# Tridiagonal eigensolver kernel: place of the grid reciprocal on VectorE, and the chosen pivots selected by TensorE

## The chip, the cores and the metric

One Trainium2 chip, all 8 cores, each with its own 16 of the 128 batches. The metric is the device time in microseconds of the slowest core. Engines are named TensorE (PE), VectorE (DVE), ScalarE (ACT), GpSimd (POOL) and SyncE (SP). "L1228" is line 1228 of the kernel before.

## The reference, cut to what matters

```python
h = relu(layernorm(x))
deg = A.sum(0) + A.sum(1) - diag(A)
L_norm = d_inv_sqrt[:, None] * (diag(deg) - A) * d_inv_sqrt[None, :]   # 128 x 128
_, U = eigh(L_norm)
out = U @ (relu((U.T @ h) @ W1 + b1) @ W2 + b2)        # per batch of 128 x 128
x = x + out
h = relu(layernorm(x))
x = x + gnn_with_lstms(h, adj, ...)                    # two graph layers, LSTMs over windows of 1 to 4
```

The expensive part is `eigh` of one 128 x 128 symmetric matrix, which every core computes for itself. Its steps are serial: tridiagonal form by Householder reflections, eigenvalues by counting negative pivots (Sturm sequences), eigenvectors by a twisted factorisation, then refinements.

## The kernel before, in words

Every engine has its instruction list written out by hand, in order, with semaphores between the engines; there is no scheduler. `then(...)` issues an instruction and waits for its end, `stt` is a scalar_tensor_tensor of VectorE.

**The tridiagonal loop**, `for k in range(STEPS)` with STEPS = 126, runs on all engines at once. In step k, w = k + 1 and the columns w to 127 are active. VectorE: inv_sigma (L1298), beta, den, tau (L1306), q_col, the sum m_col (L1312), then the next x, `x_cols[(k + 1) % 2]`. Then k_col from TensorE's product av, B (needs GpSimd's `tx`), tu (needs ScalarE's `pab`), the grid step, and the update of A, which gives `a_ready`. TensorE: a row product with x, two products with A, one with V, and between them matmuls of constant operands that only keep it busy (`keep_warm`, `warm_plan`). ScalarE: square root for sigma, copies and scalings. GpSimd: V (waits for `beta_ready`), ab (waits for `a_ready`), tx (waits for `tau_ready`), then `grid_row(k - GRID_LAG)` with GRID_LAG = 5, and at times a piece of other set-up.

**The grid** counts pivots for 16 trial eigenvalues per partition while the tridiagonal form is still being made. `grid_row(j)` on GpSimd needs the reciprocal of pivot j - 1 and makes pivot j with two operations (L445, L447), then gives `grid_pivot`. `grid_step(k)` on VectorE waits for pivot j = k - 5 and takes its reciprocal (L1228), and in every eighth step counts eight rows of pivots. So GpSimd and VectorE handle the same j in the same step k.

**The passes.** After the loop two passes (`count_negative`) with 10 shifts per eigenvalue run from both ends of the matrix to the middle on VectorE, 63 steps each of two reciprocals and two stt; the pivots stay in `pivots` (128 rows x 10 shifts = 1280 columns). ScalarE sums the signs of the outer 52 rows from either side (`early_signs_of`, L652), GpSimd turns the sums into limits, VectorE counts the rest and builds `chosen`, ten flags of which one is 1.

**The choice and the twisted steps.** GpSimd then clamps all 1280 columns (L516), multiplies by the flags (L517) and adds the ten shifts up, 18 additions (L522), into the inner parts of q_fwd and q_bwd; `pivots_chosen` tells VectorE. Meanwhile VectorE computes `d_less_lam` (L1449) and 64 steps of the outer parts (L1454 to L1461), then clamps them (L1468) and, after `pivots_chosen`, reads the inner parts (L1470). TensorE has 24 filling matmuls queued for the end of these steps.

Of the kernel before, what the change touches and what calls it, by code (L numbers as in the profile page):

```python
# [21 lines left out]
ALU = mybir.AluOpType  # L22
# [3 lines left out]
N = 128  # L26
# [101 lines left out]
def build_program(nc, x, adj, W1, b1, W2, b2, Wg0, bg0, Wg1, bg1, Wih, Whh, bih, bhh, out):  # L128
    with ExitStack() as ctx:
        def sb(name, shape):  # L130
            return ctx.enter_context(nc.sbuf_tensor(name, shape, F32))

        def sem(name):
            return ctx.enter_context(nc.semaphore(name))
# [91 lines left out]
        sign_sums, count_limits = sb("sign_sums", [N, 2 * SHIFTS]), sb("count_limits", [N, SHIFTS])  # L226
        sign_scratch, neg_shifts = sb("sign_scratch", [N, 2 * SHIFTS * (HALF - LATE)]), sb("neg_shifts", [N, SHIFTS])
# [42 lines left out]
        degree_psum, degree_ready, degree_root = sem("degree_psum"), sem("degree_ready"), sem("degree_root")  # L270
        inv_root_ready, inv_root_row = sem("inv_root_ready"), sem("inv_root_row")
        half_lap_ready, half_lap_T = sem("half_lap_ready"), sem("half_lap_T")
# [19 lines left out]
        neg_shifts_ready, early_signs = sem("neg_shifts_ready"), sem("early_signs")  # L292
        radius_ready, radius_row = sem("radius_ready"), sem("radius_row")
# [67 lines left out]
        def _(gp):  # L361
# [146 lines left out]

            for ps in range(LOCAL_PASSES):
                gp.wait_ge(early_signs, 2 * SHIFTS * (ps + 1))  # L510
                then_pool(pool.tensor_tensor(sign_sums[:, 0:SHIFTS], sign_sums[:, 0:SHIFTS], sign_sums[:, SHIFTS:2 * SHIFTS], ALU.add))
                then_pool(pool.tensor_scalar(sign_sums[:, 0:SHIFTS], sign_sums[:, 0:SHIFTS], 0.5, LATE - HALF + 0.0, ALU.mult, ALU.add))
                pool.tensor_scalar(count_limits[:, :], sign_sums[:, 0:SHIFTS], row_index, None, ALU.add).then_inc(early_counted, 1)

            gp.wait_ge(chosen_ready, 1)
            then_pool(pool.tensor_scalar(pivots, pivots, HUGE, -HUGE, ALU.min, ALU.max))  # L516
            then_pool(pool.tensor_tensor(pivots_v, pivots_v, chosen.unsqueeze(1).to_broadcast([N, N, SHIFTS]), ALU.mult))  # L517
            inner = ((q_fwd, slice(0, HALF - 1)), (q_bwd, slice(HALF + 1, N)))
            for i in range(1, SHIFTS):
                for q_, rows_ in inner:  # L520
                    first = pivots_v[:, rows_, 0] if i == 1 else q_[:, rows_]
                    then_pool(pool.tensor_tensor(q_[:, rows_], first, pivots_v[:, rows_, i], ALU.add))  # L522
            pool.tensor_copy(sign_tmp[:, 59:60], q_fwd[:, 0:1]).then_inc(pivots_chosen, 1)
# [32 lines left out]
        def _(act):  # L556
            A_ = nc.scalar

            act.wait_ge(degree_ready, 1)
# [145 lines left out]
            early_signs_of(1)  # L705
            act.wait_ge(y_norm2, 1)
# [97 lines left out]
        def _(pe):  # L804
# [15 lines left out]
            mm(bank[0][:, 0:1], adj_s[:, :], ones[:, 0:1]).then_inc(degree_psum, 1)  # L820
            keep_warm(*[CW] * 8)
            pe.wait_ge(inv_root_ready, 1)
            mm(p_row, small[:, 6:7].to_broadcast([N, N]), ident[:, 0:N]).then_inc(inv_root_row, 1)
            keep_warm(*[CW] * 3)
            pe.wait_ge(half_lap_ready, 1)
            T.transpose(p_x, B, ident[:, 0:N]).then_inc(half_lap_T, 1)
# [293 lines left out]
        def _(dve):  # L1120
# [9 lines left out]
            def c(i):  # L1130
                return small[:, i:i + 1]
# [10 lines left out]
            dve.wait_ge(degree_psum, 1)  # L1142
# [7 lines left out]
            D.tensor_scalar(c(3), c(2), 1.0, None, ALU.add).then_inc(degree_ready, 1)  # L1150
# [7 lines left out]
            D.tensor_tensor(c(6), c(9), c(1), ALU.mult).then_inc(inv_root_ready, 1)  # L1158
# [3 lines left out]
            dve.wait_ge(inv_root_row, 1)  # L1162
            then(D.tensor_tensor(Z, scratch, p_row, ALU.mult))
            dve.wait_ge(inv_root_ready, 1)
            D.tensor_scalar(B, Z, c(6), 0.5, ALU.mult, ALU.mult).then_inc(half_lap_ready, 1)
            dve.wait_ge(half_lap_T, 1)
            dve.wait_ge(half_lap_ready, 1)
# [124 lines left out]
            for k in range(STEPS):  # L1292
# [22 lines left out]
                stt(x_cols[(k + 1) % 2], q_col, m_col, y_scaled, ALU.mult, ALU.subtract).then_inc(x_ready, 1)  # L1315
                dve.wait_ge(av_psum, k + 1)
# [5 lines left out]
                grid_step(k)  # L1322
# [146 lines left out]
            dve.wait_ge(pivots_chosen, 1)  # L1469
# [235 lines left out]
```

## Time and profile before

| | us |
|---|---|
| median of 3 runs | 567.07 |
| lowest, highest | 561.60, 574.81 |
| profiled execution | 562.96 |
| its span, slowest core (core 0) | 561.1 |
| spans of the other cores | 554.9 to 557.8 |

A span runs from the first to the last instruction of a core. The profile's views used below are the page, the view of one source line, the chain of work that ended last, the timeline, and windows of time with busy times and the clock that TensorE was granted, as a share of full speed. The idle time in brackets of a row names what ended it. Matmul ends are modelled.

### The profile page before, as it was taken

What the parts mean: (1) busy time and instruction counts of PE and PEld (TensorE: products, weight loads), DVE (VectorE), ACT (ScalarE), POOL (GpSimd) and SP (SyncE); (2) the same over time, 40 slices, a digit from 0 to 9 for tenths busy, and PEclk for the clock granted to TensorE, in tenths of its full rate; (3) what the DMA queues carried; (4) which work ended last, traced back from release to release, by engine and by line L of the source; (5) the groups of instructions that cost most, each with busy time, mean ns of one, the idle gap of its engine ahead of it and who ended that gap; (6) DMA issues with size and microseconds to landing.
All of it is one profiled execution on the core that took longest, in us unless ns stands there. A gap on an engine that the chain in (4) does not pass through costs nothing.

```text
span 561.1 us, 11058 instructions; the slowest of 8 cores (554.9 to 561.1 us)
## 1 busy us (share of the span) xinstructions
PE 450.4 (80%) x2571; PEld 278.4 (50%) x2571; DVE 471.3 (84%) x2884; ACT 333.4 (59%) x1357; POOL 229.9 (41%) x847
## 2 busy tenths in 40 slices
PE   8998988999999999999994730770038999999996
PEld 4555555766666555555552620260014656445564
DVE  5999999799988888888888999997997583876665
ACT  3887766578887777777772417753001246876653
POOL 4477766566677777767776100004304000000000
PEclk9999999699999999999997775755559999999999
DMA  5300000000000000000000000000000000000002
GB/s 162 90 1 2 2 1 3 0 2 2 1 2 2 1 2 2 1 3 2 2 1 2 1 0 1 2 1 1 1 1 0 2 1 0 1 0 2 0 1 75
DMA packets 6105, 5.24 MB, mean 9 GB/s; under 512 B 244, under 2 KB 5016, under 8 KB 6040
## 3 DMA queue, kind: packets, MB, share of 16 engines
q1 hardware_dynamic: 6040, 4.54, 2.9%
q8 instruction: 20, 0.33, 0.3%
q14 instruction: 45, 0.37, 0.2%
HBM read 3.49 MB, written 1.05 MB: 8 GB/s over the span
## 4 chain that ended last, share of the span: by engine, by line
DVE 40%; PE 27%; POOL 19%; issue 8%; ACT 4%; POOLq 0%; DVEq 0%; ACTq 0%
PE bank L808 27%; DVE work L1134 13%; POOL work L458 6%; POOL grid_next_part L445 5%; DVE grid_recip L1228 5%; DVE step_cols L1134 5%; POOL late_cols L463 4%; POOL grid_pivots L447 3%; DVE work L1298 2%; DVE work L1398 1%; DVE work L1400 1%; DVE work L1456 1%; DVE work L1312 1%; ACT normal_turned L696 1%; ACT sign_scratch L652 1%
## 5 line engine op out<-in xcount | busy, mean ns | idle before, releaser
L808 PE MATMUL bank<-ones,warm_weights 128*128 128x512 f16 (+2 forms) x734 | 214.7, 368 | 39.6 <-DVE work L1134 38.5
L808 PE MATMUL bank<-work 128*128 128x1 f32 (+46 forms) x672 | 126.8, 285 | 15.2 <-DVE work L1134 8.0
L808 PEld LDWEIGHTS bank<-work 128*128 128x128 f32 x672 | 98.1, 194 | 72.4 <-DVE work L1134 48.8
L808 PEld LDWEIGHTS bank<-ones,warm_weights 128*128 128x128 f16 x734 | 84.0, 129 | 55.8 <-issue 45.0
L1134 DVE SCALAR_TENSOR_TENSOR work<-work 128x10 f32<-128x10 f32 (+6 forms) x421 | 90.1, 252 | 11.0 <-ACT work L786 10.5
L622 ACT ACTIVATE step_cols<-bank,ident_tiny,step_cols 128x1 f32<-128x1 f32 x126 | 44.3, 351 | 12.5 <-PE bank L808 0.7
L619 ACT ACTIVATE step_cols<-below,work 128x1 f32<-128x1 f32 x126 | 37.1, 294 | 23.6 <-DVE work L1298 20.1
L808 PE MATMUL bank<-H,split_weights 128*128 128x256 f16 (+2 forms) x198 | 47.6, 396 | 0.0
L777 ACT ACTIVATE work<-bank,bias_cols,sign_tmp 128x256 f32<-128x256 f32 (+2 forms) x66 | 37.0, 630 | 14.3 <-PE bank L808 14.0
L445 POOL TENSOR_SCALAR grid_next_part<-grid_recip,work 128x16 f32<-128x16 f32 x120 | 42.8, 356 | 0.1
L458 POOL TENSOR_SCALAR work<-ident,work 128x1 f32<-128x1 f32 x63 | 23.2, 368 | 47.5 <-DVE work L1134 47.3
L626 ACT ACTIVATE normal_turned<-work 128x126 f32<-128x126 f32 (+62 forms) x126 | 42.4, 337 | 0.0
L1228 DVE RECIPROCAL grid_recip<-grid_pivots 128x16 f32<-128x16 f32 x121 | 30.6, 253 | 12.6 <-POOL grid_pivots L447 8.1
L613 ACT ACTIVATE step_cols<-bank 128x1 f32<-128x1 f32 x126 | 21.5, 170 | 29.2 <-PE bank L808 28.8
L624 ACT ACTIVATE step_cols<-bank,late_cols 128x1 f32<-128x1 f32 x126 | 32.9, 261 | 9.5 <-POOL late_cols L460 1.0
L458 POOL TENSOR_SCALAR work<-ident,work,ident_x_odd 128x1 f32<-128x1 f32 x63 | 23.2, 368 | 35.5 <-DVE work L1134 35.4
L808 PEld LDWEIGHTS bank<-ident_x_odd,work 128*128 128x128 f32 x126 | 19.1, 191 | 33.4 <-DVE work L1134 33.1
L463 POOL TENSOR_SCALAR late_cols<-work 128x1 f32<-128x1 f32 x126 | 34.7, 276 | 0.4 <-issue 0.4
L460 POOL TENSOR_SCALAR late_cols<-work 128x1 f32<-128x1 f32 x126 | 34.9, 277 | 0.0
L1134 DVE SCALAR_TENSOR_TENSOR work<-bank,late_cols,work 128x126 f32<-128x126 f32 (+62 forms) x126 | 34.3, 272 | 0.0
L628 ACT ACTIVATE p_betas<-bank,work 128x1 f32<-128x1 f32 x126 | 31.9, 253 | 0.8 <-DVE work L1134 0.2
L808 PEld LDWEIGHTS bank<-H,split_weights 128*128 128x128 f16 x198 | 20.6, 105 | 23.0 <-issue 1.0
(359 smaller groups left out, 1008.8 us busy)
## 6 DMA issues: line engine op xcount, KB each, us to landing
X<-in_x_dram SPq DMA_DIRECT2D x2, 512.0 KB, 8.5
out_dram<-X SPq DMA_DIRECT2D x4, 256.0 KB, 2.4
w<-in_L_gnn_W_dram SPq DMA_DIRECT2D x2, 64.0 KB
wg<-in_L_gnn_Wg_dram SPq DMA_DIRECT2D x2, 64.0 KB
adj_s<-in_adj_dram SPq DMA_DIRECT2D x1, 64.0 KB, 1.9
bias_rows<-in_L_gnn_b_dram SPq DMA_DIRECT2D x2, 0.5 KB
bias_rows<-in_L_gnn_bg_dram SPq DMA_DIRECT2D x2, 0.5 KB
bias_rows<-in_L_gnn_bih_dram SPq DMA_DIRECT2D x1, 8.0 KB
```

Of the source, the lines that this page charges most:

```text
L445: then_pool(pool.tensor_scalar(grid_next_part[:, :], grid_recip[:, :], neg_e2[:, j - 1:j], d_row[:, j:j + 1], ALU.mult, ALU.add))
L458: pool.tensor_scalar(V[:, k:k + 1], ident[:, w:w + 1], beta, x_cols[k % 2], ALU.mult, ALU.add).then_inc(v_ready, 1)
L460: pool.tensor_scalar(ab, A[:, w:w + 1], beta, None, ALU.mult).then_inc(ab_ready, 1)
L463: pool.tensor_scalar(tx, V[:, k:k + 1], tau, None, ALU.mult).then_inc(tx_ready, 1)
L619: A_.activation(inv_below, below[:, w:w + 1], ACT.Copy, scale=inv_sigmas[:, k:k + 1]).then_inc(inv_below_ready, 1)
L622: A_.activation(y_scaled, bank[2][:, 0:1], ACT.Identity, bias=ident_tiny[:, w + 1:w + 2], scale=inv_below).then_inc(x_parts, 1)
L624: A_.activation(pab, bank[2][:, 0:1], ACT.Identity, bias=ab).then_inc(tu_parts, 1)
L626: A_.activation(x_row_tau[:, w + 1:N], x_row[:, w + 1:N], ACT.Copy, scale=taus[:, k:k + 1]).then_inc(update_parts, 1)
L777: A_.activation(unit(gate_slot[a][gi], z), unit(bank[4 * a + gi], z), GATE_FUNC[gi], bias=bias_cols[:, c:c + 1], scale=1.0 if p == 1 else ...
L808: return T.matmul(dst, lhsT, rhs, start=kw.get("start", True), stop=kw.get("stop", True))
L1134: return D.scalar_tensor_tensor(dst, in0, scalar, in1, op0, op1)
L1228: D.reciprocal(grid_recip[:, :], grid_pivots[:, j * GRID:(j + 1) * GRID]).then_inc(grid_recip_ready, 1)
```

## The change

In the tridiagonal loop of VectorE `grid_step(k)` is issued right behind the next x, ahead of k_col, B and tu. The choice of pivots moves: GpSimd clamps the pivots in place in pieces of 13 rows (130 columns) during the last pass, and 24 rows (240 columns) after `chosen_ready`; ScalarE makes ten diagonal matrices of the flags and TensorE multiplies them with the pivots of each shift, adding in PSUM; ScalarE copies the result out. ScalarE's sign sums of the last pass wait for the eight early clamps. Six semaphores of the set-up become two, with the same waits.

```diff
--- before.py
+++ after.py
@@ -54,6 +54,7 @@
 OUTER = 8
 LATE = 12
 LOCAL_PASSES = 2
+CLAMP_ROWS = 13
 HALF = N // 2
@@ -224,6 +225,7 @@
         rest2, flips = E, LU
         late_flags, zero_flags = flag_tile[:, 0:LATE * SHIFTS], flag_tile[:, LATE * SHIFTS:2 * LATE * SHIFTS]
         sign_sums, count_limits = sb("sign_sums", [N, 2 * SHIFTS]), sb("count_limits", [N, SHIFTS])
+        chosen_diag = sb("chosen_diag", [N, SHIFTS * N])
         sign_scratch, neg_shifts = sb("sign_scratch", [N, 2 * SHIFTS * (HALF - LATE)]), sb("neg_shifts", [N, SHIFTS])
         levels = [level_masks[:, i * N:(i + 1) * N] for i in range(LEVELS)]
@@ -290,6 +290,7 @@
         ln_var_ready, ln_std_ready, ln_scales, ln1_done = sem("ln_var_ready"), sem("ln_std_ready"), sem("ln_scales"), sem("ln1_done")
         low_psum = sem("low_psum")
         neg_shifts_ready, early_signs = sem("neg_shifts_ready"), sem("early_signs")
+        pivots_clamped = sem("pivots_clamped")
         radius_ready, radius_row = sem("radius_ready"), sem("radius_row")
         grid_above_ready, index_ready = sem("grid_above_ready"), sem("index_ready")
         first_diag_copied, tail_shifted = sem("first_diag_copied"), sem("tail_shifted")
@@ -506,21 +507,24 @@
             then_pool(pool.memset(ratio_up[:, 0:1], 0.0))
             then_pool(pool.memset(ratio_down[:, N - 1:N], 0.0))
+            def clamp_rows(first, end):
+                rows_ = pivots[:, first * SHIFTS:end * SHIFTS]
+                pool.tensor_scalar(rows_, rows_, HUGE, -HUGE, ALU.min, ALU.max).then_inc(pivots_clamped, 1)
+
             for ps in range(LOCAL_PASSES):
+                if ps == LOCAL_PASSES - 1:
+                    for row in range(CLAMP_ROWS, HALF - LATE + 1, CLAMP_ROWS):
+                        gp.wait_ge(fwd_pivot, ps * HALF + row + 1)
+                        clamp_rows(row - CLAMP_ROWS, row)
+                        gp.wait_ge(bwd_pivot, ps * HALF + row + 1)
+                        clamp_rows(N - row, N - row + CLAMP_ROWS)
                 gp.wait_ge(early_signs, 2 * SHIFTS * (ps + 1))
                 then_pool(pool.tensor_tensor(sign_sums[:, 0:SHIFTS], sign_sums[:, 0:SHIFTS], sign_sums[:, SHIFTS:2 * SHIFTS], ALU.add))
                 then_pool(pool.tensor_scalar(sign_sums[:, 0:SHIFTS], sign_sums[:, 0:SHIFTS], 0.5, LATE - HALF + 0.0, ALU.mult, ALU.add))
                 pool.tensor_scalar(count_limits[:, :], sign_sums[:, 0:SHIFTS], row_index, None, ALU.add).then_inc(early_counted, 1)
             gp.wait_ge(chosen_ready, 1)
-            then_pool(pool.tensor_scalar(pivots, pivots, HUGE, -HUGE, ALU.min, ALU.max))
-            then_pool(pool.tensor_tensor(pivots_v, pivots_v, chosen.unsqueeze(1).to_broadcast([N, N, SHIFTS]), ALU.mult))
-            inner = ((q_fwd, slice(0, HALF - 1)), (q_bwd, slice(HALF + 1, N)))
-            for i in range(1, SHIFTS):
-                for q_, rows_ in inner:
-                    first = pivots_v[:, rows_, 0] if i == 1 else q_[:, rows_]
-                    then_pool(pool.tensor_tensor(q_[:, rows_], first, pivots_v[:, rows_, i], ALU.add))
-            pool.tensor_copy(sign_tmp[:, 59:60], q_fwd[:, 0:1]).then_inc(pivots_chosen, 1)
+            clamp_rows(HALF - LATE, HALF + LATE)
             gp.wait_ge(y_ready, 1)
@@ -556,7 +560,7 @@
         def _(act):
             A_ = nc.scalar
-            act.wait_ge(degree_ready, 1)
+            act.wait_ge(laplacian_step, 1)
             A_.activation(small[:, 4:5], small[:, 3:4], ACT.Sqrt).then_inc(degree_root, 1)
             act.wait_ge(consts, 19)
@@ -645,6 +649,8 @@
             def early_signs_of(ps):
                 for half, (rows_, pivot) in enumerate(((slice(0, HALF - LATE), fwd_pivot), (slice(HALF + LATE, N), bwd_pivot))):
                     act.wait_ge(pivot, ps * HALF + HALF - LATE)
+                    if ps == LOCAL_PASSES - 1:
+                        act.wait_ge(pivots_clamped, 2 * (HALF - LATE) // CLAMP_ROWS)
                     if half == 0 and ps > 0:
                         act.wait_ge(early_counted, ps)
                     for i in range(SHIFTS):
@@ -703,6 +709,13 @@
                     A_.copy(H[:, bass.ds(it * (2 * CW) + i * CW, CW)], bank[6 + i][:, :]).then_inc(fed_ready, 1)
             early_signs_of(1)
+            act.wait_ge(chosen_ready, 1)
+            for i in range(SHIFTS):
+                A_.activation(chosen_diag[:, i * N:(i + 1) * N], ident[:, 0:N], ACT.Copy,
+                              scale=chosen[:, i:i + 1]).then_inc(chosen_ready, 1)
+            act.wait_ge(pivots_chosen, 1)
+            A_.copy(q_fwd[:, 0:HALF - 1], bank[3][:, 0:HALF - 1]).then_inc(pivots_chosen, 1)
+            A_.copy(q_bwd[:, HALF + 1:N], bank[3][:, HALF + 1:N]).then_inc(pivots_chosen, 1)
             act.wait_ge(y_norm2, 1)
             A_.activation(small[:, 31:32], small[:, 29:30], ACT.Sqrt).then_inc(y_norm, 1)
             act.wait_ge(y_turned, 1)
@@ -941,6 +954,13 @@
             pivots0 = LOCAL_PASSES * HALF
+            pe.wait_ge(pivots_clamped, 2 * (HALF - LATE) // CLAMP_ROWS + 1)
+            for i in range(SHIFTS):
+                pe.wait_ge(chosen_ready, i + 2)
+                last = mm(bank[3][:, 0:N], chosen_diag[:, i * N:(i + 1) * N], pivots_v[:, :, i],
+                          start=i == 0, stop=i == SHIFTS - 1)
+            last.then_inc(pivots_chosen, 1)
+
             pe.wait_ge(fed_ready, CHUNKS)
             pe.wait_ge(fwd_pivot, pivots0 + HALF - 6)
             keep_warm(*[CW] * 8)
@@ -1313,13 +1333,13 @@
                                        ALU.mult, ALU.add, m_col).then_inc(x_parts, 1)
                 dve.wait_ge(x_parts, 3 * (k + 1))
                 stt(x_cols[(k + 1) % 2], q_col, m_col, y_scaled, ALU.mult, ALU.subtract).then_inc(x_ready, 1)
+                grid_step(k)
                 dve.wait_ge(av_psum, k + 1)
                 stt(k_col, p_av[:, w:w + 1], beta, m_col, ALU.mult, ALU.add).then_inc(tu_parts, 1)
                 dve.wait_ge(tx_ready, k + 1)
                 stt(B[:, w + 1:N], p_av[:, w + 1:N], tx, A[:, w + 1:N], ALU.mult, ALU.subtract).then_inc(update_parts, 1)
                 dve.wait_ge(tu_parts, 2 * (k + 1))
                 stt(tu, tx, k_col, pab, ALU.mult, ALU.subtract).then_inc(update_parts, 1)
-                grid_step(k)
                 dve.wait_ge(update_parts, 3 * (k + 1))
                 stt(A[:, w + 1:N], x_row_tau[:, w + 1:N], tu, B[:, w + 1:N], ALU.mult, ALU.subtract).then_inc(a_ready, 1)
                 radius_setup(k, 1)
@@ -1466,7 +1486,7 @@
             q_outer, twist = q_both[:, HALF:N + HALF], x_diag
             q_done = ops(D.tensor_scalar(q_outer, q_outer, HUGE, -HUGE, ALU.min, ALU.max))
-            dve.wait_ge(pivots_chosen, 1)
+            dve.wait_ge(pivots_chosen, 3)
             ops(D.reciprocal(r_fwd[:, 0:HALF - 1], q_fwd[:, 0:HALF - 1]))
             after(q_done)
             sum_done = ops(D.tensor_tensor(scratch, q_fwd, q_bwd, ALU.add))
```

## Rows read from the trace of the kernel before

**Rows 1.** One source line, L1228, and who ended idle time before it (us, times).

```profile
L1228 DVE RECIPROCAL grid_recip<-grid_pivots x121: 239/253/255, 24.2 to 298.5; 128x16 f32<-128x16 f32 x121
...
  POOL grid_pivots L447: 8.1, 44
```

**Rows 2.** Chain of work from 200 us: start, length, engine and what.

```profile
199.99 0.25 DVE grid_recip L1228
...
200.58 0.37 POOL work L458
...
201.45 0.36 POOL grid_next_part L445
...
201.89 0.23 POOL grid_pivots L447
...
202.15 0.25 DVE grid_recip L1228
```

**Rows 3.** Timeline of the same step, VectorE: start us, us, engine, line, operation.

```profile
201.35 0.22 DVE L1134 SCALAR_TENSOR_TENSOR ident_x_odd<-step_cols,m_row 128x1 f32<-128x1 f32 x1
...
201.49 0.21 DVE L1134 SCALAR_TENSOR_TENSOR step_cols<-bank,work,m_row 128x1 f32<-128x1 f32 x1
201.61 0.26 DVE L1134 SCALAR_TENSOR_TENSOR work<-bank,late_cols,work 128x46 f32<-128x46 f32 x1
...
201.79 0.21 DVE L1134 SCALAR_TENSOR_TENSOR step_cols<-late_cols,step_cols 128x1 f32<-128x1 f32 x1
...
202.31 0.17 DVE L1134 SCALAR_TENSOR_TENSOR work<-normal_turned,step_cols,work 128x46 f32<-128x46 f32 x1
```

**Rows 4.** Timeline, VectorE, step 3, before the grid: B, tu, update.

```profile
19.25 0.34 DVE L1134 SCALAR_TENSOR_TENSOR work<-bank,late_cols,work 128x123 f32<-128x123 f32 x1
19.51 0.21 DVE L1134 SCALAR_TENSOR_TENSOR step_cols<-late_cols,step_cols 128x1 f32<-128x1 f32 x1
19.75 0.35 DVE L1134 SCALAR_TENSOR_TENSOR work<-normal_turned,step_cols,work 128x123 f32<-128x123 f32 x1
```

**Rows 5.** Windows: length, PE PEld DVE ACT POOL busy, PEclk; cores 0 (three), 1.

```profile
98.00:101.00 3.00, 2.20 (x14) 1.37 (x13) 2.70 (x20) 1.75 (x10) 1.74 (x8) 1.00 0.00 0
102.00:108.00 6.00, 6.00 (x26) 4.70 (x26) 4.34 (x28) 3.24 (x16) 2.82 (x12) 0.50 0.00 0
200.00:204.00 4.00, 3.87 (x26) 2.39 (x25) 3.64 (x28) 3.15 (x16) 2.98 (x11) 1.00 0.00 2
...
98.00:101.00 3.00, 2.27 (x15) 1.47 (x14) 2.80 (x20) 1.81 (x10) 1.75 (x7) 1.00 0.00 0
```

**Rows 6.** Timeline, core 0 at the low clock: products of two steps, VectorE's wait.

```profile
104.45 1.10 PE L808 MATMUL bank<-work 128*128 128x1 f32 x4
...
107.66 0.53 PE L808 MATMUL bank<-ident_x_odd,work 128*128 128x1 f32 x2
...
107.64 0.16 DVE L1298 RECIPROCAL work<-step_cols 128x1 f32<-128x1 f32 x1 [0.48 <-ACT step_cols L613]
```

**Rows 7.** Timeline, the choice of pivots and the twisted steps.

```profile
386.40 1.25 POOL L516 TENSOR_SCALAR work<-work 128x1280 f32<-128x1280 f32 x1 [1.22 <-DVE small L1442]
...
386.41 1.32 DVE L1449 TENSOR_SCALAR work<-work,small 128x128 f32<-128x128 f32 x1
...
387.96 2.65 DVE L1134 SCALAR_TENSOR_TENSOR work<-work 128x1 f32<-128x1 f32 x2
...
390.73 0.34 DVE L1134 SCALAR_TENSOR_TENSOR work<-work 128x1 f32<-128x1 f32 x2
...
419.86 0.23 DVE L1468 TENSOR_SCALAR work<-work 128x128 f32<-128x128 f32 x1
```

**Rows 8.** Timeline, end of the last pass: TensorE, ScalarE, VectorE.

```profile
375.74 2.32 PE L808 MATMUL bank<-w,normal_turned 128*128 128x128 f32 x10
...
378.58 0.29 ACT L652 ACTIVATE sign_scratch<-work 128x52 f32<-128x52 f32 x1
...
379.81 0.36 DVE L1134 SCALAR_TENSOR_TENSOR work<-work 128x10 f32<-128x10 f32 x2
```

More of the change, by code:

```diff
@@ L269, in build_program @@
         stored, consts, warm_consts = sem("stored"), sem("consts"), sem("warm_consts")
-        degree_psum, degree_ready, degree_root = sem("degree_psum"), sem("degree_ready"), sem("degree_root")
-        inv_root_ready, inv_root_row = sem("inv_root_ready"), sem("inv_root_row")
-        half_lap_ready, half_lap_T = sem("half_lap_ready"), sem("half_lap_T")
+        laplacian_psum, laplacian_step, degree_root = sem("laplacian_psum"), sem("laplacian_step"), sem("degree_root")
         setup_pe, setup_step = sem("setup_pe"), sem("setup_step")
@@ L819, in _ @@
             pe.wait_ge(consts, 10)
-            mm(bank[0][:, 0:1], adj_s[:, :], ones[:, 0:1]).then_inc(degree_psum, 1)
+            mm(bank[0][:, 0:1], adj_s[:, :], ones[:, 0:1]).then_inc(laplacian_psum, 1)
             keep_warm(*[CW] * 8)
-            pe.wait_ge(inv_root_ready, 1)
-            mm(p_row, small[:, 6:7].to_broadcast([N, N]), ident[:, 0:N]).then_inc(inv_root_row, 1)
+            pe.wait_ge(laplacian_step, 2)
+            mm(p_row, small[:, 6:7].to_broadcast([N, N]), ident[:, 0:N]).then_inc(laplacian_psum, 1)
             keep_warm(*[CW] * 3)
-            pe.wait_ge(half_lap_ready, 1)
-            T.transpose(p_x, B, ident[:, 0:N]).then_inc(half_lap_T, 1)
+            pe.wait_ge(laplacian_step, 3)
+            T.transpose(p_x, B, ident[:, 0:N]).then_inc(laplacian_psum, 1)
             keep_warm(*[CW] * 5)
@@ L1141, in _ @@
             dve.wait_ge(consts, 10)
-            dve.wait_ge(degree_psum, 1)
+            dve.wait_ge(laplacian_psum, 1)
             then(D.tensor_reduce(c(0), adj_s[:, :], AX_X, ALU.add))
@@ L1149, in _ @@
             then(stt(c(2), c(1), -1.0, c(0), ALU.mult, ALU.add))
-            D.tensor_scalar(c(3), c(2), 1.0, None, ALU.add).then_inc(degree_ready, 1)
+            D.tensor_scalar(c(3), c(2), 1.0, None, ALU.add).then_inc(laplacian_step, 1)
             dve.wait_ge(degree_root, 1)
@@ L1157, in _ @@
             then(stt(c(9), c(8), 1.5, c(5), ALU.add, ALU.mult))
-            D.tensor_tensor(c(6), c(9), c(1), ALU.mult).then_inc(inv_root_ready, 1)
+            D.tensor_tensor(c(6), c(9), c(1), ALU.mult).then_inc(laplacian_step, 1)
             then(stt(scratch, ident[:, 0:N], c(0), adj_s[:, :], ALU.mult, ALU.subtract))
-            dve.wait_ge(inv_root_row, 1)
+            dve.wait_ge(laplacian_psum, 2)
             then(D.tensor_tensor(Z, scratch, p_row, ALU.mult))
[L1164 to L1167, printed above, removed]
+            dve.wait_ge(laplacian_step, 2)
+            D.tensor_scalar(B, Z, c(6), 0.5, ALU.mult, ALU.mult).then_inc(laplacian_step, 1)
+            dve.wait_ge(laplacian_psum, 3)
+            dve.wait_ge(laplacian_step, 3)
             then(D.tensor_tensor(lap, B, p_x, ALU.add))
```

## The prediction

> **What bounds the kernel now.** Of the page I took only the span, 561.1 us, which stands in the table above: its shares of busy time are means over unlike stages. So I went to the two stages that the change edits. The view of one source line shows the grid reciprocal (L1228) once in each of 121 steps of the tridiagonal loop, from 24.2 to 298.5 us [rows 1]. This loop is half of the kernel, at (298.5 - 24.2) / 120 = 2.29 us a step, and 44 of these reciprocals are shown waiting 8.1 us for GpSimd's pivot.
>
> Then I followed the chain of work at 200 us [rows 2]. The reader is to see a ring: grid reciprocal on VectorE (199.99), then, by way of the A update, inv_sigma and beta of the next step, GpSimd's V (200.58) and behind it in its queue ab, tx, grid part (L445, 201.45), pivot (L447, 201.89 to 202.12), and again the grid reciprocal at 202.15, 2.16 us after the last one. TensorE is not in the ring. GpSimd's five operations, started by beta, end last. The reciprocal stands in the ring only because VectorE works in order: the update of A does not read it.
>
> The timeline shows how much slack the rest has [rows 3]. The next x is issued at 201.35, k_col at 201.49, B at 201.61, tu at 201.79. With tu done, at about 202.00, the update of A has all it needs, but VectorE stands until the pivot, takes the reciprocal at 202.15 and issues the update at 202.31.
>
> **Part 1, the reciprocal moved up.** VectorE will wait for pivot j right behind x, with k_col, B and tu queued behind the wait, and with A, on which TensorE and GpSimd wait, behind them. Does the pivot come earlier? In step k GpSimd makes pivot j = k - 5 behind V, ab and tx of the same step. Its grid part reads a reciprocal that was done at 200.24 and starts at 201.45 [rows 2]: GpSimd's own queue holds it, not VectorE. The change leaves that queue alone. So the pivot keeps its distance from V (202.12 - 200.58 = 1.54 us), and the reciprocal still starts at 202.15. But three instructions that were finished before it now follow it.
>
> The new distance from reciprocal to update is put together from issue distances: 0.16 behind the reciprocal, 0.12 from k_col to B, 0.18 from B to tu [rows 2, 3], and then tu to the update, which waits for tu's end. For this term I need a place with nothing between the two: a step before the grid starts, 19.51 to 19.75, 0.24 [rows 4]. The update moves from 202.31 to 202.15 + 0.16 + 0.12 + 0.18 + 0.24 = 202.85, by 0.54 us. With 123 columns B to tu is 0.26 [rows 4]: 0.16 + 0.12 + 0.26 + 0.24 - 0.16 = 0.62. With few columns B shrinks, and the 0.18 goes towards the 0.12 between two one-column instructions: 0.48. Mean 0.55, and 121 x 0.55 = +67 us. The update opens the next ring (inv_sigma, beta, V), so nothing hides this. The path of x through TensorE and ScalarE only gains slack. The counts of the grid, one in eight steps, stay in VectorE's queue as before: 0.
>
> **What is late next: TensorE's clock.** TensorE's work per step is fixed and the step grows from 2.15 to 2.7 us. It is busy 3.87 of 4 us at 200 us; 0.97 x 2.15 / 2.7 = 0.77 would be left. What a lower share can do, core 0 shows once: with TensorE busy 2.20 of the 3 us from 98, the clock then fell from its high level (granted 1.00, 2.4 GHz) to the low one (0.50, 1.2 GHz), and all six microseconds from 102 are at 0.50, with TensorE busy in every one. Core 1 had 2.27 of 3 and kept the high level [rows 5]. At the low level two steps of core 0 are 107.66 - 104.45 = 3.21 us apart, because five filling matmuls stand between the products in TensorE's queue [rows 6]. That period doesn't add to the late update: there VectorE's next step (L1298, 107.64) waits 0.48 us for ScalarE's square root behind TensorE [rows 6], which swallows most of 0.54. So the bounds are: high level throughout, +67; low level throughout, 121 x (3.21 - 2.29) = +111. The share to be expected, 0.77, is nearer to the 0.73 of core 0's bad stretch than to today's 0.97. I expect the clock to fall repeatedly and to come back each time, since TensorE is then always busy, and take 0.4 of the way between the bounds: +85.
>
> The Trainium skill, page TensorE: Matmul & The Clock Gate, section A second HAM failure mode: psum-queue depth-cycling, tells of a clock that goes to and fro where TensorE idles briefly between groups of matmuls. Core 0's one episode agrees; that rule alone would give the price of the alternation, +85, where a clock untouched by short gaps would give +67.
>
> **Part 2, the chosen pivots.** Before, GpSimd clamps 1280 columns from 386.40 in 1.25 us, multiplies and adds them, beside VectorE's 64 twisted steps, whose end (419.86, the clamp of q_outer) comes far behind it [rows 7]. Its length is hidden; removing it is worth nothing in itself. But VectorE is held beside it: d - lambda (L1449) takes 1.32 us, where a VectorE clamp of the same size takes 0.23, and the first pair of twisted updates takes 2.65 us where the next takes 0.34 [rows 7]. That gives back 1.09 + 2.31 = 3.4 us. The new work is hidden: ten scaled copies of 128 columns on ScalarE (52 columns take 0.29 [rows 8], so at most 0.7 each: 7 us), ten matmuls of 128x128 in f32 on TensorE (2.32 us at the low clock [rows 8]), two copies. From 386.4 this ends before 397 and is read at about 417: 20 us of cover, with ScalarE and TensorE otherwise idle.
>
> Against it: GpSimd clamps in nine pieces now, eight of 130 columns during pass 2 and one of 240 at the end. For VectorE they cost between nothing and their whole length; 130/1280 of 1.25 us is 0.13, a short GpSimd operation takes 0.22 (L447 [rows 2]), so at most 0.35 a piece and 3 us for nine. In rows 2 and 3 GpSimd works beside VectorE all the time with no instruction of VectorE stretched, so I take 0.4 us for all. The Trainium skill, page SBUF — State Buffer, section Who interferes with whom, says that a GpSimd instruction that reads SBUF and a VectorE instruction with two SBUF inputs exclude each other. The pair of 2.65 us agrees; by that rule the nine pieces would cost up to their full 3 us, and part 2 would be near 0. ScalarE's sign sums of pass 2 also wait for eight clamps. VectorE's last pair of the pass is at 379.81, and a step is no shorter than that pair, 0.36, so row 52 is there eleven steps earlier, by 375.9, and the last clamps by 376.6; ScalarE comes at 378.58, behind copies of its own [rows 8]: 2 us of cover. Were it gone, each microsecond of clamps would move the count of pass 2 by one. I take -3 us for part 2, between -3.4 and 0.
>
> **Part 3, semaphores of the set-up merged.** Same waits, same order: 0.
>
> **Sum.** The profiled execution took 562.96 us, its span and 1.9 us around it. 563 + 85 - 3 = 645. The three runs shown have a median of 567.07, 4 us above it; I lean a little towards it and forecast 647.
>
> **Rivals.** (a) The clock stays high: 563 + 67 - 3 = 627. For it: core 1 kept its clock with nearly core 0's share. Against: that stretch was 3 us long, here it is the whole loop. (b) The clock is low nearly throughout: 563 + 111 - 3 = 671. Against: it was high again on core 0 at 200 us with equal work queued. (c) The other side: the pivot is ready when VectorE comes for it. Then the reciprocal sits before k_col, everything behind it shifts by 0.16, and the update comes at 201.79 + 0.16 + 0.24 = 202.19 instead of 202.31: 121 x -0.12 = -15, in all 545. It needs the pivot 0.55 us earlier than now to break even (reciprocal at 202.31 - 0.70 = 201.61). Nothing shortens GpSimd's string; only if it runs faster without VectorE's k_col, B and tu beside it could some hundredths be won. (d) The move does nothing, since the wait is absorbed elsewhere, and only part 2 counts: 560. The ring of rows 2 speaks against it.
>
> **Chances.** Forecast (clock to and fro) 0.52; (a) 0.25; (b) 0.17; (c) 0.03; (d) 0.03. The range reaches from a little under (a), where 0.51 a step would give 622, to a little over (b), 676. Two per cent is about what a measurement of this kernel can tell from no change: faster 0.03, same 0.03, slower 0.94.
>
> **What would show it.** Right: a wait of 0.6 to 0.8 us for GpSimd's pivot behind x in each step, 80 us or more before L1228 in all; the update issued 0.7 us behind the reciprocal; steps of 2.7 us at the high clock and 3.2 at the low; stretches of granted clock 0.50 in the loop; L1449 under 0.5 us. Wrong: the pivot's end nearer to V than 1.54 us, a step that doesn't grow, granted clock 1.00 through the loop (then a), or sign sums of pass 2 waiting for GpSimd.

## Result and profile after

| | before | after |
|---|---|---|
| median of 4 runs, us | 570.64 | 647.95 |
| lowest, highest | 561.60, 574.81 | 647.18, 649.45 |
| profiled execution | 562.96 | 647.36 |
| its spans, eight cores | 554.9 to 561.1 | 641.5 to 645.6 |

The ratio is 1.149, with a 95% interval of 1.138 to 1.159: slower. The forecast was 647. A program here has a second, slower state that some executions fall in, so this ratio and those below take fast executions alone (of before they are 561.60 and 567.07 here), while the medians are over all.

First the page of after: its span, the granted clock in 40 slices of 16.1 us, and the two groups of VectorE with the largest new waits.

```profile
span 645.6 us, 11100 instructions; the slowest of 8 cores (641.5 to 645.6 us)
PEclk9999999799979867555555555557765899999998
L1248 DVE RECIPROCAL grid_recip<-grid_pivots 128x16 f32<-128x16 f32 x121 | 30.5, 252 | 41.3 <-POOL grid_pivots L448 36.5
L1332 DVE CUSTOM_DVE_ANT_0 work<-bank,work 128x127 f32<-128x127 f32 (+62 forms) x126 | 27.7, 220 | 19.8 <-PE bank L821 19.6
```

The grid reciprocal (L1228 before, L1248 now) waits 41.3 us, 36.5 of them for GpSimd's pivot; in [rows 1] it was 8.1. A second wait is new: VectorE's sum m_col (L1332) stands 19.6 us for TensorE.

**Where the time went.** Three marks cut both traces of core 0, the slowest in either: inv_sigma of step 5, inv_sigma of step 125, and the clamp of q_outer that ends the twisted steps. Between the first two lie 274.21 us before (22.39 to 296.60) and 359.93 after (22.36 to 382.29): +85.72. Between the last two lie 123.26 before (to 419.86 [rows 7]) and 119.81 after (to 502.10): -3.45. Together +82.27, and VectorE's last instruction ends 82.2 us later. The other 2 us lie behind it; 1.4 of them are the output, which took 3.8 us to land instead of 2.4.

**One step at the high clock.** VectorE's timeline of after; it is the counterpart of [rows 3].

```profile
196.18 0.22 DVE L1154 SCALAR_TENSOR_TENSOR work<-step_cols,m_row 128x1 f32<-128x1 f32 x1
196.98 0.25 DVE L1248 RECIPROCAL grid_recip<-grid_pivots 128x16 f32<-128x16 f32 x1 [0.57 <-POOL grid_pivots L448]
197.15 0.12 DVE L1154 SCALAR_TENSOR_TENSOR step_cols<-bank,work,m_row 128x1 f32<-128x1 f32 x1
197.19 0.27 DVE L1154 SCALAR_TENSOR_TENSOR work<-bank,late_cols,work 128x63 f32<-128x63 f32 x1
197.38 0.21 DVE L1154 SCALAR_TENSOR_TENSOR step_cols<-late_cols,step_cols 128x1 f32<-128x1 f32 x1
197.62 0.28 DVE L1154 SCALAR_TENSOR_TENSOR work<-normal_turned,step_cols,work 128x63 f32<-128x63 f32 x1
```

x is issued at 196.18. Then VectorE stands 0.57 us for the pivot, although k_col, B and tu could run, and the update follows the reciprocal by 197.62 - 196.98 = 0.64 us, where it followed by 0.16 in [rows 2, 3]. GpSimd's queue in the same step:

```profile
195.40 0.37 POOL L459 TENSOR_SCALAR work<-ident,work,ident_x_odd 128x1 f32<-128x1 f32 x1 [1.21 <-DVE work L1154]
195.75 0.27 POOL L461 TENSOR_SCALAR late_cols<-work 128x1 f32<-128x1 f32 x1
196.00 0.27 POOL L464 TENSOR_SCALAR late_cols<-work 128x1 f32<-128x1 f32 x1
196.26 0.38 POOL L446 TENSOR_SCALAR grid_next_part<-grid_recip,work 128x16 f32<-128x16 f32 x1
196.72 0.22 POOL L448 TENSOR_TENSOR grid_pivots<-grid_next_part,grid 128x16 f32<-128x16 f32 x1
```

From V (195.40) to the pivot's end (196.94) it is 1.54 us, as in [rows 2]. The ring is the old one, with three more instructions in it.

**The clock.** Windows of core 0 of after: a high stretch, a short fall, and the end of the loop. Columns: TensorE, its weight loads, VectorE, ScalarE, GpSimd (busy us and instructions), granted clock, DMA share, GB/s.

```profile
140.00:176.00 36.00, 26.62 (x182) 18.86 (x182) 27.77 (x185) 23.97 (x112) 20.22 (x76) 1.00 0.00 1
176.00:187.00 11.00, 10.36 (x43) 8.02 (x44) 7.63 (x48) 5.73 (x27) 4.47 (x17) 0.53 0.01 3
260.00:380.00 120.00, 120.00 (x503) 91.61 (x501) 82.39 (x548) 60.49 (x309) 58.98 (x219) 0.50 0.00 1
```

The reader is to see two things. With TensorE busy 26.62 of 36 us the clock was still at its high level (1.00, 2.4 GHz), and after a fall of some ten microseconds (176 to 187) it came back. From step 83 (about 252 us) it was at the low one (0.50, 1.2 GHz), and it stayed there to the end of the loop, with TensorE busy in every one of 120 us. The other seven cores went the same way: short falls first, then one that began at step 82 to 85 and lasted beyond the loop. Nearly half of the loop's loss lies there. Up to inv_sigma of step 84 (254.66; 208.84 before) after takes 232.30 us and before 186.45: +45.85 over 79 steps, 0.58 a step. The last 41 steps take 127.63 and 87.76: +39.87, 0.97 a step.

A step of that end, first VectorE and then TensorE. Its sum m_col waits for TensorE at 343.76, inv_sigma of the next step for ScalarE at 345.51, and the pivot is nearly there when VectorE comes for it: this row has no wait.

```profile
343.76 0.17 DVE L1332 CUSTOM_DVE_ANT_0 work<-bank,work 128x15 f32<-128x15 f32 x1 [0.38 <-PE bank L821]
344.32 0.25 DVE L1248 RECIPROCAL grid_recip<-grid_pivots 128x16 f32<-128x16 f32 x1
344.91 0.23 DVE L1154 SCALAR_TENSOR_TENSOR work<-normal_turned,step_cols,work 128x14 f32<-128x14 f32 x1
345.51 0.16 DVE L1318 RECIPROCAL work<-step_cols 128x1 f32<-128x1 f32 x1 [0.36 <-ACT step_cols L617]
```

```profile
342.04 1.01 PE L821 MATMUL bank<-ones,warm_weights 128*128 128x512 f16 x2
342.85 0.87 PE L821 MATMUL bank<-work 128*128 128x1 f32 x4
343.56 0.37 PE L821 MATMUL bank<-ones,warm_weights 128*128 128x256 f16 x1
343.73 0.45 PE L821 MATMUL bank<-work 128*128 128x15 f32 x2
344.02 1.01 PE L821 MATMUL bank<-ones,warm_weights 128*128 128x512 f16 x2
344.82 0.45 PE L821 MATMUL bank<-ident_x_odd 128*128 128x15 f32 x2
345.11 1.01 PE L821 MATMUL bank<-ones,warm_weights 128*128 128x512 f16 x2
```

TensorE's queue is full: the filling matmuls (warm_weights) stand between the products, and it is 345.11 - 342.04 = 3.07 us from one step to the next.

**The choice of pivots**, VectorE, ScalarE, TensorE and GpSimd of after, the counterpart of [rows 7].

```profile
470.97 0.17 DVE L1452 TENSOR_TENSOR work<-work,count_limits 128x10 f32<-128x10 f32 x1 [1.67 <-POOL count_limits L524]
472.10 0.45 DVE L1469 TENSOR_SCALAR work<-work,small 128x128 f32<-128x128 f32 x1
472.78 0.35 DVE L1154 SCALAR_TENSOR_TENSOR work<-work 128x1 f32<-128x1 f32 x2
...
463.78 0.58 ACT L709 COPY H<-bank 128x512 f32<-128x512 f32 x1 [0.95 <-PE bank L821]
464.26 0.30 ACT L658 ACTIVATE sign_scratch<-work 128x52 f32<-128x52 f32 x1
...
472.58 4.89 PE L821 MATMUL bank<-work,chosen_diag 128*128 128x128 f32 x20 [8.84 <-POOL work L512]
...
461.29 0.67 POOL L512 TENSOR_SCALAR work<-work 128x130 f32<-128x130 f32 x2 [6.32 <-DVE work L1154]
472.08 0.39 POOL L512 TENSOR_SCALAR work<-work 128x240 f32<-128x240 f32 x1 [1.22 <-DVE small L1462]
```

d - lambda takes 0.45 us instead of 1.32 and the first pair 0.35 instead of 2.65: 3.2 of the 3.45 us. From d - lambda to the clamp of q_outer it is 33.45 us before and 472.10 to 502.10 = 30.00 after. From the loop's end to d - lambda it is 89.81 in both (296.60 to 386.41, 382.29 to 472.10). That the two are equal is chance: on the eight cores this stretch is 86.9 to 89.8 before and 88.1 to 89.8 after, while the 33.45 and 30.00 are the same on every core within 0.02.

### The profile page after: what moved, and what is told of

It reads as the page before. It is cut to its first block, busy times and chain, and to the rows that moved or that the text cites. A ratio compares the mean times of both kernels' runs of the same rounds, so it can differ in the third digit from the quotient of the medians.

```text
span 645.6 us, 11100 instructions; the slowest of 8 cores (641.5 to 645.6 us)
## 1 busy us (share of the span) xinstructions
PE 514.1 (80%) x2591; PEld 346.2 (54%) x2591; DVE 486.5 (75%) x2884; ACT 337.2 (52%) x1369; POOL 220.3 (34%) x835
## 4 chain that ended last, share of the span: by engine, by line
PE 46%; DVE 30%; POOL 13%; issue 6%; ACT 4%; POOLq 0%; DVEq 0%; ACTq 0%
PE bank L821 46%; DVE work L1154 12%; POOL work L459 4%; POOL grid_next_part L446 4%; POOL late_cols L464 3%; DVE grid_recip L1248 3%; DVE step_cols L1154 2%; POOL grid_pivots L448 2%; DVE work L1418 1%; DVE work L1476 1%; DVE work L1420 1%; ACT normal_turned L702 1%; DVE work L1318 1%; ACT sign_scratch L658 1%; DVE work L1474 1%
## 5 line engine op out<-in xcount | busy, mean ns | idle before, releaser
L821 PE MATMUL bank<-ones,warm_weights 128*128 128x512 f16 (+2 forms) x734 | 264.5, 442 | 22.5 <-DVE work L1154 21.3
L821 PEld LDWEIGHTS bank<-work 128*128 128x128 f32 x672 | 135.5, 253 | 82.8 <-DVE work L1154 56.9
L821 PE MATMUL bank<-work 128*128 128x1 f32 (+46 forms) x672 | 142.9, 313 | 30.9 <-DVE work L1154 26.0
L821 PEld LDWEIGHTS bank<-ones,warm_weights 128*128 128x128 f16 x734 | 102.4, 155 | 38.8 <-issue 27.8
L1154 DVE SCALAR_TENSOR_TENSOR work<-work 128x10 f32<-128x10 f32 (+6 forms) x421 | 88.2, 247 | 11.0 <-ACT work L799 10.5
L1248 DVE RECIPROCAL grid_recip<-grid_pivots 128x16 f32<-128x16 f32 x121 | 30.5, 252 | 41.3 <-POOL grid_pivots L448 36.5
L821 PEld LDWEIGHTS bank<-ident_x_odd,work 128*128 128x128 f32 x126 | 28.1, 249 | 47.9 <-DVE work L1154 41.7
L821 PE MATMUL bank<-ident_x_odd,work 128*128 128x1 f32 x126 | 25.6, 273 | 24.1 <-DVE work L1154 24.1
L1332 DVE CUSTOM_DVE_ANT_0 work<-bank,work 128x127 f32<-128x127 f32 (+62 forms) x126 | 27.7, 220 | 19.8 <-PE bank L821 19.6
L1154 DVE SCALAR_TENSOR_TENSOR work<-normal_turned,step_cols,work 128x126 f32<-128x126 f32 (+62 forms) x126 | 35.9, 285 | 4.5
L821 PEld LDWEIGHTS bank<-ident_x_odd 128*128 128x128 f32 x126 | 28.2, 247 | 16.0 <-DVE ident_x_odd L1154 12.5
```

Source lines behind the costliest of these rows:

```text
L821: return T.matmul(dst, lhsT, rhs, start=kw.get("start", True), stop=kw.get("stop", True))
L1154: return D.scalar_tensor_tensor(dst, in0, scalar, in1, op0, op1)
L1248: D.reciprocal(grid_recip[:, :], grid_pivots[:, j * GRID:(j + 1) * GRID]).then_inc(grid_recip_ready, 1)
L1332: D.tensor_tensor_reduce(scratch[:, w:N], p_rowx[:, w:N], x_row[:, w:N], 1.0, 0.0, ALU.mult, ALU.add, m_col).then_inc(x_parts, 1)
```

## Experiments

The first four tell apart the move, the rest of the change, the length of the delay and the clock.

**e1: the move undone, the rest of the change kept.**

```diff
-                grid_step(k)
                 dve.wait_ge(av_psum, k + 1)
 ...
                 stt(tu, tx, k_col, pab, ALU.mult, ALU.subtract).then_inc(update_parts, 1)
+                grid_step(k)
```

> The changed kernel with the grid step back at its old place, behind tu; the chosen pivots stay on TensorE. My theory (part 1 costs about 86 us, part 2 gives about 3 us): about 3.4 us under the kernel before, ratio 0.994, the stretch from the last inv_sigma of the loop to the clamp of q_outer 119.8 us instead of 123.3, the loop as before. Rival (the slowing comes in part from the choice of pivots, by contention of GpSimd's pieces or by ScalarE's and TensorE's new work): above the kernel before, up to +3 us.

Measured 571.27 us beside 570.81 before: 1.005, 0.997 to 1.012. The 80 us are gone, so they belong to the move. The forecast 0.994 is not shown by the metric. The stretch that it was to come from is: from d - lambda to the clamp of q_outer it is 30.02 us here, on core 3. From the last inv_sigma to that clamp core 3 takes 120.92, where 119.8 was expected. Over the executions that the ratio is made of, the median span of a core is 555.65 us here and 557.9 before. What keeps the slowest core from showing it is probably the clock. In the profiled execution it fell at the end of the loop on two cores, and in each of the 13 executions some core had a mean clock under 0.90 (of before, in 14 of 17). Core 3 of e1, the slowest:

```profile
200.00:280.00 80.00, 76.87 (x489) 46.24 (x489) 69.74 (x529) 59.39 (x299) 57.89 (x216) 1.00 0.01 2
280.00:290.00 10.00, 10.00 (x44) 7.44 (x44) 6.79 (x48) 5.21 (x27) 5.45 (x21) 0.50 0.00 0
```

Its last 6 steps take about 3.07 us each instead of 2.08.

**e2: the kernel before with the move alone.**

```diff
+                grid_step(k)
                 dve.wait_ge(av_psum, k + 1)
 ...
                 stt(tu, tx, k_col, pab, ALU.mult, ALU.subtract).then_inc(update_parts, 1)
-                grid_step(k)
```

> The kernel before with nothing but the grid step moved up to right behind x. My theory: the whole slowing is here, +86 us, about 652 us and ratio 1.15, with the reciprocal starting 1.5 us behind GpSimd's V as before and the update of A about 0.7 us behind the reciprocal. Rival (the move and the pivots' choice slow each other): less than +60 us.

Measured 650.98: 1.150, 1.137 to 1.162. The loop takes 361.17 us, the update follows the reciprocal by 0.673 on average, and from d - lambda (again 1.32 us) to the clamp of q_outer it is 33.45, as before. The two parts don't touch each other.

**e3: the reciprocal half way, between B and tu.**

```diff
-                grid_step(k)
                 dve.wait_ge(av_psum, k + 1)
 ...
                 stt(B[:, w + 1:N], p_av[:, w + 1:N], tx, A[:, w + 1:N], ALU.mult, ALU.subtract).then_inc(update_parts, 1)
+                grid_step(k)
                 dve.wait_ge(tu_parts, 2 * (k + 1))
```

> The changed kernel with the grid step between B and tu, so that only tu follows it. My theory (each instruction queued behind the wait adds its issue distance, tu's being 0.16 + 0.24 less the 0.16 of today): the update comes 0.41 us behind the reciprocal, a step 0.25 us longer than in the kernel before at the high clock, 121 x 0.25 = +30 us, and less of the clock's fall, since TensorE keeps a busy share of about 0.87: 590 to 605 us. Rival (it is the clock that costs, and any longer step lets it fall for good): steps of 3.1 us at the low clock and over 630 us. Rival 2 (any place ahead of tu costs the same): about 648 us.

Measured 613.93: 1.086, 1.077 to 1.095, above the expected 590 to 605. The step's part came as worked out: update behind reciprocal 0.357 us, and steps at the high clock longer by 0.22 to 0.25. What missed is the clock. Windows of core 0, the fastest but one (597.4 us):

```profile
180.00:220.00 40.00, 34.38 (x215) 20.70 (x214) 33.32 (x231) 27.34 (x135) 25.44 (x94) 1.00 0.01 2
260.00:300.00 40.00, 38.19 (x183) 27.42 (x183) 28.99 (x199) 22.12 (x113) 21.96 (x83) 0.64 0.00 1
```

On core 5, which sets the end (612.1), it fell near step 87 and stayed low to the end of the loop. The other seven cores had the same fall at steps 95 to 103.

**e4: the changed kernel with one more 512-column filling matmul a step.** In `warm_plan`, which gives the columns of the filling:

```diff
-        return (512,), (256,), (512, 512)
+        return (512, 512), (256,), (512, 512)
 ...
-        return (512,), (512, 256), (512, 512)
+        return (512, 512), (512, 256), (512, 512)
 ...
-        return (512, 128), (256,), (512, 512)
-    return (512, 512), (256,), (512, 512)
+        return (512, 512, 128), (256,), (512, 512)
+    return (512, 512, 512), (256,), (512, 512)
```

> The changed kernel with one more 128x512 filling matmul behind the row product of each step, 0.21 us at the high clock, in a stretch where TensorE would wait for the update of A. It computes the same. My theory (0.55 us a step are the wait's, the rest of the 86 us is the low clock): the clock stays high in most of the loop, steps of 2.72 us, 625 to 632 us. Rival a (the clock has no part, the step is 3.1 us long for another reason in the second half of the loop): 648 us or more. Rival b (the clock falls in spite of it): steps of 3.5 us where it is low, over 660 us.

Measured 637.57: 1.127, 1.118 to 1.137. It beats the changed kernel's 647.95, but lies above the expected range. Core 6 had the highest mean clock, 0.912, and has a span of 622.1: 67.2 over the fastest core of before (554.9), some 70 without the gain of part 2. Its clock was high until step 123, and from inv_sigma of step 5 to that of step 125 it takes 338.9 us; the median core of before takes 270.8. These 68 us are the price of the move with the clock nearly intact; what the extra matmul adds is in it. Core 2 took longest, 635.3 us:

```profile
260.00:300.00 40.00, 34.12 (x210) 19.98 (x210) 29.22 (x210) 24.00 (x120) 23.46 (x87) 1.00 0.01 2
340.00:380.00 40.00, 39.16 (x157) 27.68 (x157) 23.13 (x160) 17.19 (x88) 19.33 (x74) 0.50 0.00 1
```

It was high until about step 110 and then low to the end of the loop, at 3.5 us a step, since one more matmul stands in the queue. No core of e4 fell between step 4 and step 110, where every core of the changed kernel fell four to six times. So here more filling made falls rarer and each of them dearer.

**e5: the changed kernel without any filling in the loop.** The result is the same. All returns of `warm_plan` become one:

```diff
+    return (), (), ()
```

> The changed kernel with all filling matmuls of the tridiagonal loop left out; it computes the same. TensorE's clock should be low through the whole loop. My theory (a low clock costs the changed kernel only by the filling matmuls that stand in TensorE's queue; the ring pivot, reciprocal, k_col, B, tu, update needs nothing fast of TensorE): steps of 2.7 to 2.85 us at the low clock, the loop 335 us, in all 620 to 632 us. Rival (the products themselves at the low clock make the steps 3.1 us long, filling or not): 648 us or more.

Measured 627.72: 1.116, 1.109 to 1.122, inside the expected range. Windows of core 0:

```profile
40.00:100.00 60.00, 47.77 (x165) 37.73 (x164) 47.68 (x287) 37.62 (x171) 34.41 (x131) 0.50 0.00 1
200.00:300.00 100.00, 80.19 (x299) 68.51 (x298) 77.56 (x519) 61.14 (x300) 56.73 (x211) 0.50 0.00 1
```

At the low clock from end to end it is 20 us faster than with the filling: narrow steps take 2.6 us, not 3.07. In the changed kernel the filling that is meant to hold the clock costs more than it brings.

**e8: the same without filling, with the move undone.** The edit of e1, and

```diff
+    return (), (), ()
```

> The kernel of e1_undo_move (grid step at its old place, pivots chosen on TensorE) without the filling matmuls of the tridiagonal loop; it computes the same, with TensorE's clock low through the loop. It asks what the filling is worth where the move is not made. Theory (the ring through GpSimd bounds the step at any clock, as long as TensorE's queue is short): steps of 2.2 to 2.35 us, the loop 5 to 15 us longer than with a high clock, 570 to 585 us. Rival (with the old order the products of x, A and V at the low clock are on the path at once): steps over 2.5 us, over 600 us. Rival 2 (filling is of no use at all): under 562 us.

Measured 595.59: 1.054, 1.044 to 1.063, above the expected 570 to 585 and under its rival's 600, so neither holds; narrow steps take 2.34 us. Filling thus gains some 28 us in the old order (the ratios are 1.054 and 1.005, of about 565 us), in which TensorE is nearly always busy and the clock mostly holds, and loses 647.95 - 627.72 = 20 in the new one. On the median core of the traces, whose clock does not fall in the old order, the gain in the loop is 308.4 - 270.8 = 38 us. And the move costs 627.7 - 595.6 = 32 us here. Why not 67? One step of e8, VectorE on core 4:

```profile
226.50 0.25 DVE L1242 RECIPROCAL grid_recip<-grid_pivots 128x16 f32<-128x16 f32 x1
226.66 0.22 DVE L1148 SCALAR_TENSOR_TENSOR work<-normal_turned,step_cols,work 128x46 f32<-128x46 f32 x1
227.03 0.16 DVE L1312 RECIPROCAL work<-step_cols 128x1 f32<-128x1 f32 x1 [0.15 <-ACT step_cols L611]
```

The reciprocal no longer waits for GpSimd; inv_sigma waits for ScalarE behind TensorE. None of the 121 grid reciprocals of e8 waited for the pivot on core 4, where the changed kernel waits 41.3 us. At the low clock TensorE's products set part of the step, and a late update lies beside them.

**e6: one more step of lag for VectorE's grid.** It takes pivot k - 6 in step k, which GpSimd made a step earlier, and the last one after the loop. The place of the line is that of the changed kernel.

```diff
-                j = k - GRID_LAG
+                j = k - GRID_LAG - 1
 ...
+            grid_step(STEPS)
```

> The changed kernel, but VectorE takes in step k the reciprocal of pivot k - 6 while GpSimd still makes pivot k - 5, so the pivot is a whole step old when VectorE comes for it behind x; one reciprocal more follows the loop. It computes the same. My theory (the loss comes from waiting in front of k_col for a pivot made in the same step): no wait for GpSimd is left, the update comes about 1.9 us behind inv_sigma instead of 2.05 in the kernel before, steps of about 2.05 us in the narrow half, and since they are shorter the clock stays high: 545 to 560 us, under the kernel before. Rival (the place itself is bad: a reciprocal of 16 columns ahead of k_col delays tu and the update by 0.17 us each step, and the shorter steps run into TensorE's filling matmuls): 568 us or more.

Measured 557.11 beside 567.86: 0.990, 0.984 to 0.995. It beats the changed kernel by 14%, and the kernel before by 1%, less than the 2% from which a difference counts as one here. The groups of waits of core 0 between 150 and 280 us (who waited for whom; us, times, longest), with no line for L1248 among them:

```profile
PEld bank L821 <- DVE work L1154: 30.4, 74, 0.7
POOL grid_next_part L446 <- DVE grid_recip L1248: 24.3, 60, 0.6
```

and its timeline of VectorE:

```profile
203.68 0.22 DVE L1154 SCALAR_TENSOR_TENSOR ident_x_odd<-step_cols,m_row 128x1 f32<-128x1 f32 x1
203.81 0.25 DVE L1248 RECIPROCAL grid_recip<-grid_pivots 128x16 f32<-128x16 f32 x1
203.98 0.13 DVE L1154 SCALAR_TENSOR_TENSOR step_cols<-bank,work,m_row 128x1 f32<-128x1 f32 x1
```

x, reciprocal and k_col follow each other by 0.13 and 0.17 us. The wait has turned round, GpSimd waits for VectorE, and the chain of work around 200 us runs through VectorE alone. The clock stays at 1.00 through the loop. It is the wait in the middle of an in-order queue that costs, not the place itself.

The place gains little by itself, though. From inv_sigma of step 5 to that of step 125 e6 takes 270.0 us on its median core, and before 270.8: wide steps are a little longer, narrow ones shorter. The ratio is worth some 6 us, of which the choice of pivots can give 3.4 and the loop 0.8. The clock can have a part in the rest: in e6's six executions no core had a mean clock under 0.90, while in 8 of 11 of before some core had. That was not tested, and the lag at the old place was not run either, so what the place adds to the lag stays open.

**e7: e6 with less filling** in steps 60 and up, to see whether the filling lies on the path in e6 or holds the clock.

```diff
-    return (512, 512), (256,), (512, 512)
+    return (512, 256), (256,), (512, 512)
```

> As e6_lag_6, with the second filling matmul behind the row product cut from 512 to 256 columns from step 60 on. Theory: if in e6_lag_6 the products with A wait behind the filling, this is up to 0.1 us a step shorter, 6 us in all. Rival: the clock falls more often and for good in the last steps, 5 to 15 us more than e6_lag_6 on the slowest core.

Measured 578.48: 1.024, 1.015 to 1.033; 21 us lost against e6. Core 5:

```profile
214.00:234.00 20.00, 18.87 (x122) 11.86 (x122) 18.62 (x133) 14.96 (x74) 14.41 (x54) 1.00 0.00 1
240.00:260.00 20.00, 20.00 (x92) 15.48 (x91) 14.46 (x99) 11.41 (x56) 10.54 (x39) 0.50 0.00 1
```

Before the fall, at 234 us, the steps are those of e6, mostly 2.0 to 2.3 us; from step 97 they take 2.85 to 2.93. My theory fell and its rival holds in kind, with 21 us where it said 5 to 15: the filling costs no time on the path there, it holds the clock. All eight cores fell, at steps 93 to 120.

## Why the prediction was right, and where it was wrong

**Part 1, the term of 67 us: right in mechanism and size.** The pivot keeps its distance from V (1.54 us in the step shown). The update follows the reciprocal by 0.673 us on average where 0.70 was forecast, the small rest because k_col runs 0.04 ahead of B after a wait and not 0.12 [rows 3]. From step 5 to step 36, at the high clock in both kernels, a step grew by (93.96 - 76.45) / 31 = 0.56 us; the forecast was 0.55 on average. e2 gives the whole loss to this line, and core 6 of e4 gives 68 us for it in the loop with the clock nearly untouched.

**The clock's term: right in total, wrong in its course.** "+85" came out as +85.72, of which 0.56 x 120 = 67 are the step's and some 18 the clock's, as forecast. But "to fall repeatedly and to come back each time, since TensorE is then always busy" failed at its second half. Up to step 83 it held: four short falls on core 0, near 119, 177, 218 and 231 us, of up to 14 us each. From step 83 on the clock did not come back, with TensorE busy throughout; e2, e3, e4 and e7 show the same on all eight cores, and e1 on two at its very end. The step that failed is the choice of 0.4 of the way by the share of 0.77: from 20 to 120 us TensorE was busy 72.47 us and the granted clock was 0.99. Two errors met, falls that cost next to nothing in the first two thirds (45.85 - 79 x 0.56 = 1.6 us) and one that lasted 42 steps at the end, which holds 41 x (0.97 - 0.56) = 17 of the clock's 18 us. That the sum was hit is luck. The low-clock step of 3.21 us, taken from wide steps [rows 6], was 3.06 to 3.21 from step 84 on and 3.2 to 3.4 in the short falls. The rule of the Trainium skill (TensorE: Matmul & The Clock Gate, section A second HAM failure mode: psum-queue depth-cycling) is borne out by the short falls only: by alternation alone the last third would not lie at 0.50.

**The wait before L1248: wrong in size.** "80 us or more" was forecast and 41.3 measured. Two things failed in it: the size of one wait, and the counting of every step's wait at high-clock values. A single wait is 0.57 us at 196 us, where 0.6 to 0.8 was forecast. Core 6 of e4, at the high clock for nearly all of the loop, waits 66.1 us in all before this line, so 80 was too much even there. In the low steps the wait is nearly nil: there m_col waits 19.6 us for TensorE and inv_sigma 18.7 us for ScalarE, so x itself comes late and the pivot is ready. The prediction did say that the waits at the low clock take the late update's place; it did not carry that into its check.

**Part 2: right, -3.45 for a forecast of -3.** The equal stretches ahead of d - lambda are chance, as said above; what part 2 gave is the 33.45 to 30.00 behind it, the same on every core. The stall of d - lambda and of the first pair went as worked out, but for 0.45 instead of 0.23 us in d - lambda, beside which the last clamp (472.08) runs. The eight early pieces came at 0.4 us, which is what was taken for all nine: from the first reciprocal of the last pass (433.36) to its last step's (466.65) VectorE takes 33.29 us, where the same stretch took 32.87 before (346.69 to 379.56). On core 0 even this isn't paid, since VectorE waits 1.67 us for the count's limits (3.07 before), and those come behind ScalarE's copies and sign sums. On four cores of before that wait is under 0.05 us; there nothing covers the 0.4. The rows of after with a pair of updates beside a clamp show how small it is:

```profile
454.27 0.21 DVE L1418 RECIPROCAL work<-work 128x10 f32<-128x10 f32 x1
454.40 0.21 DVE L1420 RECIPROCAL work<-work 128x10 f32<-128x10 f32 x1
454.52 0.47 DVE L1154 SCALAR_TENSOR_TENSOR work<-work 128x10 f32<-128x10 f32 x2
455.15 0.36 DVE L1154 SCALAR_TENSOR_TENSOR work<-work 128x10 f32<-128x10 f32 x2
```

The pair beside GpSimd's clamps of 454.30 takes 0.47, the next 0.36. By the rule of the Trainium skill (SBUF — State Buffer, section Who interferes with whom) a clamp and an update with two SBUF inputs exclude each other; the trace agrees in kind, but VectorE lost 0.1 us to two clamps of 0.67 us and not their length, and part 2 was not near 0. The two reciprocals that run beside the first clamp take their usual 0.21 us. "Ten matmuls (2.32 us)" was undersized: they show as 20 passes and took 4.89 us, within their cover. The eight early clamps were done at 461.96, 2.3 us ahead of the sign sums at 464.26; 2 us had been forecast. This cover is that of core 0. On core 4 of after ScalarE came earlier and its sign sums waited 0.85 us for the clamps, which the prediction had named as a sign of being wrong; VectorE's wait for the limits was 0.04 us there.

**Part 3** left nothing that shows: inv_sigma of step 5 comes at 22.39 before and 22.36 after.

**Rivals.** (a), the high clock throughout, fell by the windows, though the first third went its way. (b), low nearly throughout, is what the last third did. (c) needs a pivot that is ready; e6 makes that by a step of lag, and then the loop gains 0.8 us on a core with the clock high, where (c) said 15. (d) fell by the 36.5 us before L1248.

## What to carry to other kernels

An in-order engine should come for another engine's result where that result is a step old, or last in its step. The moved line alone cost 80 us (e2), with a wait in front of work that was ready; with a lag of one step the loss is gone (e6); so ask first of a moved instruction when its operand is ready, and what stands behind it. Filling matmuls pay where they hold the clock and cost where it falls all the same: 28 us gained in one order of this loop, 20 lost in the other, so they are to be weighed again after every change to the length of a step.

## What was not expected of the hardware

- A low clock can last while TensorE is busy in every microsecond: 0.50 from 252 to 382 us, over 42 steps of at most 45 columns. Earlier in the loop it came back, within 14 us on core 0 and within 21 on any core of this kernel. Over the eight traces with filling in the loop, and all their cores, every fall that began up to step 80 was given back, and every one that began at step 82 or later (45 columns or fewer) lasted to the loop's end. What separates the two was not tried and stays open.
- The clock held for nearly 100 us with TensorE idle for more than a quarter of them, and fell in e7 at 234 us behind a stretch with TensorE busy 18.87 of 20 us. Core 0 of after:

```profile
20.00:120.00 100.00, 72.47 (x427) 45.82 (x428) 77.89 (x501) 61.18 (x294) 56.35 (x215) 0.99 0.01 1
```

- Part of the spread of the kernel before (560 to 577 us over these runs) can come from the same: in e1, whose loop is that of before, five cores have spans of 553 to 556 us, and the two with the lowest clocks (0.895, 0.897) have 562.0 and 561.4. No long execution of before was traced, so this is not shown.
